# Making the second attention's first weights, projections and stacks inside the channel mix that runs before it

### What is the reference?

```python
x = x + L0_xattn(layernorm(x), ctx, ctx, mask)   # 16 heads, softmax over the keys
x = x + L0_ffn(layernorm(x))                     # the channel mix:
    # xr, xk = mu * x + (1 - mu) * x_prev
    # out = sigmoid(xr @ Wr.T) * (square(relu(xk @ Wk.T)) @ Wv.T)
x = x + L1_xattn(layernorm(x), ctx, ctx)         # 16 heads, no mask, as follows:
    # q = xn @ Wq.T + bq; k = ctx @ Wk.T + bk; v = ctx @ Wv.T + bv
    # probs = softmax(q k / 4, axis=heads); out = probs @ v @ Wo.T + bo
x = x + L1_ffn(layernorm(x))                     # top 2 of 8 experts, 256 -> 1024 -> 256
```

### Which lines change?

A class Heads now holds the second attention's weights, its buffers for q, k, v and x, and the semaphores for them; it is made before the channel mix and outlives it. The channel mix loads these buffers, and its last seven batches are written out instead of looped. In six of them (steps 0 to 5, batches 9 to 14) TensorE, ScalarE and VectorE also do attend_heads' preparation for batches 0 and 1: the mean of the router's weights, both k and q projections with their parts, the value projection of batch 0, and the normalizing up to batch 2. Means and deviations are made for the first six row tiles there, and for the others at the start of attend_heads. Two more PSUM buffers hold the projections. SyncE writes the parts and reads the stacks in the channel mix. The constants of the routing are loaded there too. attend_heads starts with its first scores. The methods of Heads that are not shown hold the same instructions as the functions of the same names in attend_heads before.

```diff
-def channel_mix(nc, kit, d):
+class Heads:
...
+    def load_weights(self, sp):
+        d = self.d
+        for buf, n in ((self.bq, "bq"), (self.bk, "bk"), (self.bv, "bv"), (self.bo, "bo")):
+            sp.dma_start(buf[:, :], d[n]).then_inc(self.misc_in, 16)
+        sp.dma_start(self.wr[:, :, :], d["wr"].rearrange("(c p) e -> p c e", p=P)).then_inc(self.misc_in, 16)
+        for buf, w in ((self.wk, "wkT"), (self.wq, "wqT"), (self.wv, "wvT"), (self.wo, "woT")):
+            sp.dma_start(buf[:, :, :], d[w].rearrange("(c p) n -> p c n", p=P)).then_inc(self.w_in, 16)
+        self.load_ctx(sp, 0, 0)
+        self.load_ctx(sp, 1, 1)
+        for n, buf in self.kit.constants.items():
+            sp.dma_start(buf[:, :], d[n]).then_inc(self.constants_in, 16)
+    def load_ctx(self, sp, b, par):
+        sp.dma_start(self.ctxT[:, par, :, :], self.d["ctxT"][:, bass.ds(b * S, S)].rearrange("(c p) n -> p c n", p=P))\
+            .then_inc(self.ctx_in[par], 16)
+    def first_stacks(self, sp):
+        self.k.write(sp, 0, 0)
+        self.q.write(sp, 0, 0)
+        self.k.stack(sp, 0, 0)
+        self.q.stack(sp, 0, 0)
+        self.k.write(sp, 1, 1)
+        self.q.write(sp, 1, 1)
+        sp.wait_ge(self.v_ready, 1)
+        self.load_ctx(sp, 2, 0)
+        self.k.stack(sp, 1, 1)
+        self.q.stack(sp, 1, 1)
+        sp.wait_ge(self.misc_in, 16 * 5)
+        sp.wait_ge(self.w_in, 16 * 4)
+        sp.wait_ge(self.constants_in, 16 * len(self.kit.constants))
...
+    def deviations(self, act, i, tiles):
+        act.wait_ge(self.var_ready, i + 1)
+        act.activation(self.rstd[:, 1, tiles], self.rstd[:, 0, tiles], ACT.Sqrt).then_inc(self.sd_ready, 1)
+    def variances(self, dve, tiles):
+        dve.tensor_scalar(self.rstd[:, 0, tiles], self.kit.mv[:, tiles, 1], EPS, None, ALU.add).then_inc(self.var_ready, 1)
+        dve.tensor_scalar(self.shift_mean[:, 0, tiles], self.kit.mv[:, tiles, 0], -1.0, None, ALU.mult).then_inc(self.shift_ready, 1)
+    def scales(self, dve, i, tiles):
+        dve.wait_ge(self.sd_ready, i + 1)
+        dve.reciprocal(self.rstd[:, 0, tiles], self.rstd[:, 1, tiles]).then_inc(self.shift_ready, 1)
+        dve.wait_ge(self.shift_ready, 3 * i + 2)
+        dve.tensor_tensor(self.shift_mean[:, 1, tiles], self.shift_mean[:, 0, tiles], self.rstd[:, 0, tiles], ALU.mult)\
+            .then_inc(self.shift_ready, 1)
@@ channel_mix @@
+def channel_mix(nc, kit, d, heads):
...
+        q, k = heads.q, heads.k
+        FIRST = slice(0, 3 * QT)
+        T0 = B - 7
@@ channel_mix, all engines @@
         def batches(eng, body):
             body(0, 0, True, False)
-            with eng.Fori(1, B - 2, 2) as b:
+            with eng.Fori(1, T0 - 1, 2) as b:
                 body(b, 1, False, False)
                 body(b + 1, 0, False, False)
-            body(B - 1, 1, False, True)
+            for b in range(T0, B):
+                body(b, b % 2, False, b == B - 1)
@@ channel_mix, sync @@
         @block.gpsimd
@@ channel_mix, gpsimd @@
+            pool.memset(heads.va[:, :, :, :, :], 0.0).then_inc(heads.zeros_ready, 1)
             pool.wait_ge(setup, 4)
@@ channel_mix, scalar @@
+                step = b - T0 if isinstance(b, int) else -1
+                if step == 0:
+                    heads.deviations(act, 0, FIRST)
+                if step == 1:
+                    k.take_part(act, 0, 0, 1, heads.k_ps, next_k, heads.bk)
+                    heads.take_xnT(act, 0, next_b)
+                if step == 2:
+                    q.take_part(act, 0, 0, 1, heads.q_ps, next_b, heads.bq)
+                    k.take_part(act, 1, 1, 0, heads.k_ps, next_k, heads.bk)
+                if step == 3:
+                    k.take_part(act, 1, 1, 2, heads.k_ps, next_k, heads.bk)
+                    heads.take_v(act, 0, 0, next_b)
+                if step == 4:
+                    q.take_part(act, 1, 1, 0, heads.q_ps, next_b, heads.bq)
+                if step == 5:
+                    q.take_part(act, 1, 1, 2, heads.q_ps, next_b, heads.bq)
                 gates(b)
+                if step == 0:
+                    k.take_part(act, 0, 0, 0, heads.k_ps, next_k, heads.bk)
+                    act.wait_ge(heads.shift_ready, 3)
+                    heads.normalize(act, 0)
+                if step == 1:
+                    k.take_part(act, 0, 0, 2, heads.k_ps, next_k, heads.bk)
+                    q.take_part(act, 0, 0, 0, heads.q_ps, next_b, heads.bq)
+                if step == 2:
+                    q.take_part(act, 0, 0, 2, heads.q_ps, next_b, heads.bq)
+                    k.take_part(act, 1, 1, 1, heads.k_ps, next_k, heads.bk)
+                    heads.normalize(act, 1)
+                if step == 3:
+                    heads.take_xnT(act, 1, next_b)
+                if step == 4:
+                    q.take_part(act, 1, 1, 1, heads.q_ps, next_b, heads.bq)
+                if step == 5:
+                    heads.normalize(act, 2)
             batches(act, body)
+            act.preload_act_table_set("sqrt_and_others")
@@ channel_mix, vector @@
+            dve.tensor_scalar(heads.minus_i[:, :], kit.ident[:, :], -1.0, None, ALU.mult).then_inc(heads.setup, 1)
+            dve.memset(heads.mean_of[:, :], 1.0 / D).then_inc(heads.wr_ready, 1)
...
+                step = b - T0 if isinstance(b, int) else -1
+                if step == 0:
+                    heads.variances(dve, FIRST)
+                    dve.wait_ge(heads.wr_mean, 1)
+                    dve.tensor_tensor(heads.wr_centred[:, :, :], heads.wr[:, :, :], next_k[:, 0:1, 0:E].to_broadcast([P, KC, E]),
+                                      ALU.subtract).then_inc(heads.wr_ready, 1)
                 dve.wait_ge(y_ps, b + 1)
                 dve.wait_ge(gate_ready, b + 1)
                 dve.tensor_tensor(upd[:, :, :], ps_y[:, :, :], gate[:, :, :], ALU.mult).then_inc(upd_ready, 1)
+                if step == 0:
+                    heads.scales(dve, 0, FIRST)
@@ channel_mix, tensor @@
+                step = b - T0 if isinstance(b, int) else -1
+                if step == 0:
+                    pe.wait_ge(heads.misc_in, 16 * 5)
+                    pe.wait_ge(heads.wr_ready, 1)
+                    for c in range(KC):
+                        mm = pe.matmul(next_k[:, 0, 0:E], heads.mean_of[:, :], heads.wr[:, c, :], start=c == 0, stop=c == KC - 1)
+                    mm.then_inc(heads.wr_mean, 1)
+                if step == 1:
+                    k.subtract(pe, 0, 0, 0, next_k, heads.minus_i)
+                    heads.step_xnT(pe, 0, next_b)
+                if step == 2:
+                    q.subtract(pe, 0, 0, 0, next_b, heads.minus_i)
+                    pe.wait_ge(k.parted, 1)
+                    heads.step_k(pe, 1, 1, next_k)
+                if step == 3:
+                    k.subtract(pe, 1, 1, 1, next_k, heads.minus_i)
+                    pe.wait_ge(q.parted, 1)
+                    heads.step_v(pe, 0, 0, next_b)
+                if step == 4:
+                    heads.step_q(pe, 1, next_b)
+                if step == 5:
+                    q.subtract(pe, 1, 1, 1, next_b, heads.minus_i)
                 pe.wait_ge(mixed, 2 * b + 2)
                 if not isinstance(b, int) or b > 0:
...
                 mm.then_inc(y_ps, 1)
+                if step == 0:
+                    pe.wait_ge(heads.w_in, 64)
+                    pe.wait_ge(heads.setup, 1)
+                    pe.wait_ge(heads.wr_ready, 2)
+                    heads.step_k(pe, 0, 0, next_k)
+                if step == 1:
+                    k.subtract(pe, 0, 0, 1, next_k, heads.minus_i)
+                    heads.step_q(pe, 0, next_b)
+                if step == 2:
+                    q.subtract(pe, 0, 0, 1, next_b, heads.minus_i)
+                    k.subtract(pe, 1, 1, 0, next_k, heads.minus_i)
+                if step == 3:
+                    pe.wait_ge(heads.v_ready, 1)
+                    heads.step_xnT(pe, 1, next_b)
+                if step == 4:
+                    q.subtract(pe, 1, 1, 0, next_b, heads.minus_i)
             batches(pe, body)
-def attend_heads(nc, kit, d):
+def attend_heads(nc, kit, d, heads):
@@ attend_heads, tensor @@
@@ -1402,26 +1513,6 @@
                     last = pe.matmul(ps_a[:, 1, 0:E], xT[:, c, :], wr_centred[:, c, :], start=c == 0, stop=c == KC - 1)
                 last.then_inc(l_ps, 1)
-            pe.wait_ge(wr_in, 16)
-            pe.wait_ge(wr_ready, 1)
-            for c in range(KC):
-                last = pe.matmul(ps_a[:, 0, 0:E], mean_of[:, :], wr[:, c, :], start=c == 0, stop=c == KC - 1)
-            last.then_inc(wr_mean, 1)
-            step_k(0, 0)
-            step_xnT(0)
-            step_q(0)
-            for j in range(2):
-                k.subtract(pe, 0, 0, j, ps_k, minus_i)
-                q.subtract(pe, 0, 0, j, ps_b, minus_i)
-            pe.wait_ge(q.parted, 1)
-            step_v(0, 0)
-            pe.wait_ge(v_ready, 1)
-            step_xnT(1)
-            step_k(1, 1)
-            step_q(1)
```

(144 more changed lines are left out.)

45 lines of the change are left out of this document (14 added, 31 removed).

### Where does the old version spend its time?

The page is one execution under the profiler, slowest core; times in us unless marked ns, Lnnn a source line. Parts: engine busy times, 40 slices in busy tenths (PEclk is TensorE's granted clock), DMA queues, the critical chain, the costliest instruction groups (busy, mean ns, idle before and its releaser), DMA issues. The chain is left out here.

```text
span 1607.1 us, 38278 instructions
## 1 busy us (share of the span) xinstructions
PE 1381.1 (86%) x12965; PEld 1155.6 (72%) x12994; DVE 1166.4 (73%) x2820; ACT 941.7 (59%) x2055; POOL 1084.7 (67%) x826
## 2 busy tenths in 40 slices
PE   2799999999858866989889898735999999999996
PEld 2577777777646644666666665435999999999996
DVE  4488888888948854999999999673555556655563
ACT  0588887887823335666666665372555555555553
POOL 3888888988225523767677777524777777777774
PEclk7799999999989987999999999767999999999998
DMA  5777777788210016545355464097777777778774
GB/s 198 161 190 213 187 189 209 174 204 222 87 33 0 0 46 131 126 107 124 102 113 118 98 135 84 15 384 263 210 216 212 206 214 217 212 207 229 211 203 113
DMA packets 115620, 255.71 MB, mean 159 GB/s; under 512 B 14880, under 2 KB 74528, under 8 KB 109280
## 3 DMA queue, kind: packets, MB, share of 16 engines
q1 hardware_dynamic: 74832, 151.32, 36.4%
q0 software_dynamic: 37440, 102.26, 23.1%
q10 hardware_dynamic: 3280, 1.25, 0.3%
HBM read 193.70 MB, written 61.08 MB: 159 GB/s over the span
## 5 line engine op out<-in xcount | busy, mean ns | idle before, releaser
L1199 POOL TENSOR_TENSOR c_pr<-c_ex,c_rden 128x1024 f32<-128x1024 f32 x128 | 253.2, 1982 | 130.4 <-DVE c_rden L1256 129.7
L2014 PE MATMUL e_ps_y<-e_w_high,e_hT 128*128 128x256 f32 x1248 | 231.5, 285 | 10.4 <-DMA e_w_low<-weights_low,low_at 10.0
L1998 PE MATMUL e_ps_h<-e_rowsT,e_w_high 128*128 128x256 f32 x1248 | 238.5, 284 | 1.7 <-DMA e_w_low<-weights_low,low_at 1.7
L1831 ACT ACTIVATE e_h<-e_ps_h,e_b_now 128x256 f32<-128x256 f32 x312 | 129.6, 466 | 168.6 <-PE e_ps_h L1998 153.8
L333 ACT ACTIVATE a_pr<-a_masked,a_nmx 128x256 f32<-128x256 f32 x512 | 216.9, 499 | 2.7 <-DVE a_nmx L484 2.7
L1889 POOL DMA_INDIRECT e_w_low<-weights_low,low_at x156 | 162.2, 1040 | 61.3 <-issue 36.0
L1998 PEld LDWEIGHTS e_ps_h<-e_rowsT,e_w_high 128*128 128x128 f32 x1248 | 200.9, 192 | 2.1 <-issue 2.1
L2014 PEld LDWEIGHTS e_ps_y<-e_w_high,e_hT 128*128 128x128 f32 x1248 | 191.0, 189 | 14.3 <-issue 13.9
L484 DVE CUSTOM_DVE_ANT_0 a_masked<-a_ps_s,a_mask_f 128x256 f32<-128x256 f32 x512 | 186.3, 420 | 6.8 <-PE a_ps_s L648 3.8
L1935 DVE TENSOR_TENSOR e_hT<-e_h,e_hT 128x512 fp32r<-128x512 f32 x156 | 108.1, 693 | 109.1 <-ACT e_hT L1839 108.1
L1237 DVE TENSOR_REDUCE c_mxb<-c_ps_s 128x64 bf16<-128x1024 f32 x128 | 153.0, 1195 | 46.6 <-PE c_ps_s L1361 43.8
(11 more groups left out here) (229 smaller groups left out, 3083.8 us busy)
## 6 DMA issues: line engine op xcount, KB each, us to landing
a_w_whole<-in_w SPq DMA_DIRECT2D x16, 1024.0 KB, 8.4
weights_low<-a_w_low SPq DMA_DIRECT2D x16, 1024.0 KB, 5.5
w<-in_w SPq DMA_DIRECT2D x8, 2048.0 KB, 22.5
a_k_stacked<-k_parts SPq DMA_DIRECT2D x96, 128.0 KB, 7.0
c_k_stacked<-k_parts SPq DMA_DIRECT2D x96, 128.0 KB, 4.4
k_parts<-a_k_parts SPq DMA_DIRECT2D x16, 384.0 KB, 8.3
q_parts<-a_q_parts SPq DMA_DIRECT2D x16, 384.0 KB, 8.9
a_q_stacked<-q_parts SPq DMA_DIRECT2D x16, 384.0 KB, 4.7
```

The lines of the kernel that those rows point to most:

```text
L1199: pool.tensor_tensor(pr[:, i, :, qs].rearrange("p h q -> p q h"), ex[:, i % 2, qs, :], rden[:, (2 * i + u) % DENS, :].unsqueeze(2).to_broa ...
L1831: last = act.activation(h[:, p % 2, i, :], ps_h[:, f, :], ACT.Relu, bias=b1[:, f:f + 1])
L1998: last = pe.matmul(ps_h[:, f, :], w1_pair((w_high, w_low)[a], p)[:, c, P * (f % 2):P * (f % 2 + 1)], rowsT[b][:, c, :], start=c == 0 and ( ...
L2014: last = pe.matmul(ps_y[:, t, :], hT[a][:, p % 2, i, P * t:P * (t + 1)], w2_pair((w_high, w_low)[b], p)[:, i, :], start=p == 0 and t == 0 ...
```

### How long did it take before?

| what | value |
|---|---|
| median of 3 runs | 1607.61 us |
| the profiled execution | 1608.93 us, span 1607.1 us |
| PE, DVE, ACT, POOL busy over the span | 86%, 73%, 59%, 67% |
| from one b_ps_k (L910) to the next, channel mix | 7.12 us |
| turning a batch in the channel mix (L901, 4 transposes) | 0.60 us busy |
| last instruction of the channel mix ends | 582.97 us |
| first instruction of attend_heads | 583.76 us |
| first scores of attend_heads (L1361) | 617.88 us |
| PE busy, 583 to 600 us and 600 to 618 us | 7.46 of 17.00 us, 10.13 of 18.00 us |
| granted clock, 560 to 583, 583 to 600, 600 to 618 us | 1.00, 0.60, 0.89 |

### Faster or slower?

Faster: a run takes 1.7% less time than it did.

The changed kernel takes 1579.86 us (median of four runs, 1577.75 to 1582.03), against 1608.15 us for the kernel before in the same comparison: a ratio of 0.9833, with an interval of 0.9821 to 0.9845. That is 28 us less. The forecast was 1588 us with a range of 1579 to 1598.

What follows compares the result with a forecast made beforehand. TensorE was taken as nearly full in the mix, so added work costs time beyond 0.85 us idle per batch. Sum: 34.1 removed - 1 block start + 2 - 16 mix growth = 19 us saved; 1588 us predicted, range 1579 to 1598.

Steps and rivals of the forecast that it cites:

- the clock: First scores of attend_heads: the sum's + 2 us, for their granted clock.
- what goes away: Start of attend_heads: 34.1 us from its first load to its first scores move off the path.
- 1 us of block start: Start of attend_heads: about 1 us of the removed stretch stays.
- the stacks of batch 1: End of the mix: they have the last batch to arrive in, so should not hold the block's end.
- the size of TensorE's part: Channel mix: 14.3 us of TensorE work added, five steps hide 0.85 us each (4.2 us), 10 us paid.
- the cause and size of step 0: Channel mix, step 0: ScalarE's table switches to square root and back, 1.28 us each, chained through the gate: about 4 us.
- handovers and clearing: Channel mix: small ScalarE-TensorE waits within steps, and clearing the value buffer at its start, add about 2 us.
- the strongest way to a slower kernel: Mix: TensorE-ScalarE handovers become waits, each of six steps stretched 6 us; mix grows 36 us, about 1611 us; slower: 0.03.

### Why was the prediction right, and which terms were off?

The forecast was 1588 us, in a range of 1579 to 1598; the kernel takes 1579.86. The direction was right, and so was the mechanism in the main: the idle stretch goes, and the mix grows by less than that. The gain was forecast as 19 us and is 28. The range held by 0.9 us at its lower end, with some luck: the mix grew by 6.1 us and not by 16, an error of 9.9 us, and the 2 us that the sum adds for the clock, which never came, hid part of it.

**The main cause.** Before, the kernel had a stretch between the two phases in which TensorE was busy for half the time (17.59 us of the 35 from 583 to 618 us) and VectorE hardly at all (3.55 us): 34.12 us from the start of the second attention to its first scores, a chain of loads, normalizing, projections, splitting into parts, and a trip through DRAM for the stacks. In the changed kernel these are 0.18 us. The same work costs the channel mix 6.1 us (133.30 us instead of 127.22). The difference, 27.9 us, is the whole gain; after the first scores nothing is gained. With the loads alone moved into the mix the kernel took 1601.34 us and reached the first scores 6.0 us earlier; the other 21.9 us come from the chain of projections, parts and stacks.

**Right: what goes away.** The forecast took 34.1 us off and left 1 us of block start; 0.18 us is left. The forecast also said that the stacks of batch 1 arrive within the last batch of the mix. The last of them lands 4 us after the next block has begun, but it holds nothing up: the first scores follow the block's start without a wait for a DMA, and they are those of batch 0.

**Wrong: the size of TensorE's part.** The forecast put 14.3 us of TensorE work into the mix, of which 4.2 us would fit, so 10 us paid. Paid were about 3.8: 3.3 in steps 1 to 4 and 0.6 in step 0, less 0.1 in step 5. Two things in this term were off. It took the durations of rows as what each costs, 1.99 us for a projection, 0.60 for a turning and 0.39 for a subtraction. In steps 1 to 4, where TensorE never waits, the next instruction starts 1.73, 0.43 and 0.22 us after the start of each, so the same list is 11.3 us. And it said that apart from the 0.85 us before the k projection nothing in a batch was spare; by the starts, the three projections and the turning that a batch of the mix had already need 5.62 us of 7.12, so 1.50 us were. With these the batches of steps 1 to 4 come out at 8.22, 8.01, 8.00 and 7.57 us, and they measured 8.21, 7.99, 8.00 and 7.56. With one more projection behind the output projection of each batch, the batches of steps 1 to 4 grew by 1.73 us each and the looped ones, which have room, by 0.61 (to 7.73 us), where row durations and 0.85 us would have given 1.14.

**Wrong: the cause and size of step 0.** The forecast charged 4 us to ScalarE's change of function table and back, through the gate. Step 0 was 3.02 us longer, 0.6 of them its own work in the queue and 2.4 beyond it, but through another wait: TensorE's first moved projection stood behind VectorE's centring of the router weights, which VectorE did only after mixing the next batch, so it started 2.2 us late. The gate did come late, and VectorE waited 2.11 us for it, but TensorE's queue had no wait from there to the end of step 4, so this cost nothing. With variances and centring ahead of the mixing, and both table loads of 1.28 us in place, the step fell from 10.13 to 7.90 us, the first scores came 2.1 us earlier and the kernel took 1576.40 us; there the gate was ready when VectorE came to it.

**Wrong: handovers and clearing.** The 2 us for small waits between ScalarE and TensorE and for clearing the value buffer didn't appear. In steps 1 to 4 the measured batch lengths are the sum of TensorE's distances within 0.02 us, so no handover held TensorE up; the clearing (2.69 us on GpSimd) runs while TensorE waits 9.4 us for the mix's own weights.

**Wrong: the clock.** The sum has + 2 us for the granted clock of the first scores, which the earlier trace rows gives as 0.70. No run shows this term, and in the changed kernel it gained nothing: the granted clock in the first 11 us of scores is 0.50 after the change (589.7 to 600.7 us) as before (618 to 629 us). The mix had run at 1.00 in both (560 to 585.7 us and 560 to 582 us); after the change TensorE idles for 4.1 us between it and the scores. With TensorE kept busy there by four projections that nobody reads, the first scores ran at 1.00 and the clock fell to 0.50 within 5 us anyway, in a stretch in which TensorE was busy for 2.09 of 4 us; the stretch up to full speed shrank by only 0.4 us, and the kernel took 1582.43 us. What it would take to keep the clock through the first batch of scores was not tried.

In sum, in us: 34.1 - 0.2 removed, 3.3 for steps 1 to 4 and 3.0 for step 0 paid, 0.2 back in step 5 and the batch after it, is 27.8 us, against 27.9 in the traces. What was forecast as the strongest way to a slower kernel, waits between TensorE and ScalarE in every step, did not occur.

### What carries over to other kernels?

What a stage can take in was read here from the starts of its queue, not from the lengths of its rows (1.73 us from a projection to the next instruction, against a row of 1.89 to 1.99): sum the distances between instructions that follow without a wait, and compare with the period. Spare time counted only at the place where the queue had it: of the 1.50 us free in a batch, a projection behind the output projection used about 1.1 and cost 0.61. Split over the places, a bit before the gate projection and a bit behind the output projection as here, most of the moved work was free: 9.3 us of work cost 3.3 us. An operand that a moved instruction needs is best made ahead of the long work of the engine that makes it: three small VectorE instructions behind a mixing of 2.45 us cost 2.2 us.

### What did the runs show that was not expected?

- With the loads already done, the chain of projections from the normalizing to the first scores took 26.87 us instead of 24.49. TensorE started on it at once and ran its first 9 us at a granted clock of 0.50, while in the kernel before, the q projection of batch 0 came later in its block (13.8 us after its first instruction) and ran at a clock of 1.00 (1.99 us against 3.78).
- Four more projections at the end of the mix, whose results nobody reads, kept the granted clock at 1.00 over the change of block; it fell in the stretch from 592 to 596 us, in which TensorE was busy for 2.09 us.
- Writing out the last seven batches of the mix instead of looping six of them, with no work in them, made the mix 0.5 us shorter (126.73 against 127.22 us, one profiled execution each).
